# A decoder layer on one core: attention's normalised x is turned by a transposing transfer, and the order of two roots on POOL is exchanged

## The diff under test

From tile 4 on, the normalised x is no longer turned by TensorE. ScalarE splits `x_xn` into 16-bit planes in a part of the buffer `q2` that is free then, SyncE issues a transposing DMA of the planes, and ScalarE joins them into `xcT`, all at the end of the body in which x was normalised. For this VectorE normalises x before the convolution of the next tile rather than at the end of the body, and POOL takes the roots in the order mixer, queries, keys, x's layer norm, feed-forward (before: queries, mixer, keys, feed-forward, x's layer norm). TensorE's third group of queries also waits until the keys have been copied out of bank X2, as the transposes did before.

```diff
+        x_halves = c_flat[:, 2 * D:3 * D].bitcast(U16)
+        x_halvesT = c_flat[:, 3 * D:4 * D].bitcast(U16).rearrange("p (g n) -> p g n", g=2 * DC)
+        M_TURN, C_TURN, X_TURN = 4, 2, 4
...
 # SyncE
+            def turn_x(t):
+                count(sp, s["x_planes"], t - X_TURN + 1)
+                sp.sem_inc(s["sp_waited"].sem, 1)
+                count(sp, s["x_turned"], (t - X_TURN) * 16)
+                sp.sem_inc(s["sp_waited"].sem, 1)
+                sp.dma_start_transpose(x_halvesT, x_halves).then_inc(s["x_turned"].sem, 16)
...
                     turn_c(i)
+                if not isinstance(i, int) or X_TURN <= i < TILES:
+                    turn_x(i)
                 if not isinstance(i, int) or 2 < i < TILES + 2:
                     turn_h(i - 3)
...
 # POOL
             def second(ms, mn, m, xa, xb, f, fb):
+                if m is not None:
+                    m_rms(m)
                 if xa is not None:
                     x_rms(xa)
-                if m is not None:
-                    m_rms(m)
                 if xa is not None:
                     x_khat(xa)
+                if m is not None:
+                    x_norm(m)
                 if f is not None:
                     f_rms(f)
-                if m is not None:
-                    x_norm(m)
                 if mn is not None:
                     m_dt_log(mn)
...
 # ScalarE
+            def x_split_halves(t):
+                after(act, s["x_xn"], t + 1)
+                count(act, s["x_turned"], (t - X_TURN) * 16)
+                sc.copy(x_halves.rearrange("p (g n) -> p g n", g=2),
+                        x_xn[:].bitcast(U16).rearrange("p (n g) -> p g n", g=2)).then_inc(s["x_planes"].sem, 1)
+
+            def x_join_halves(t):
+                count(act, s["x_turned"], (t - X_TURN + 1) * 16)
+                after(act, x_Q[3], t)
+                after(act, s["x_TT"], t)
+                sc.copy(xcT[:, 0:DC, :].rearrange("p c n -> p (c n)").bitcast(U16).rearrange("p (n g) -> p g n", g=2),
+                        x_halvesT.rearrange("p (g c) n -> p g (c n)", g=2)).then_inc(s["x_TT"].sem, 1)
...
-                if xa is not None:
+                if xa is not None and isinstance(xa, int) and xa < X_TURN:
                     x_T_copy(xa)
...
                     x_khat(xa)
+                if m is not None and (not isinstance(m, int) or m >= X_TURN):
+                    x_split_halves(m)
                 if mn is not None:
                     m_tanh_bc(mn)
                 if xa is not None:
                     x_kT_copy(xa)
                 if m is not None:
                     c_join_halves(m)
+                if m is not None and (not isinstance(m, int) or m >= X_TURN):
+                    x_join_halves(m)
...
 # VectorE
                 if mn is not None:
                     m_silu_z(mn)
+                if m is not None:
+                    x_norm(m)
+                if mn is not None:
                     m_conv_bc(mn)
...
                     m_silu_bc(mn)
-                if m is not None:
-                    x_norm(m)
...
 # TensorE
                 elif g == 1:
                     after(pe, s["x_scaled1"], t)
+                elif g == 2:
+                    after(pe, s["x_kT"], t)
...
-                if xa is not None:
+                if xa is not None and isinstance(xa, int) and xa < X_TURN:
                     x_transpose(xa)
```

More of the change, by code:

```diff
@@ L205, in decoder_layer @@
         c_halvesT = c_flat[:, D:2 * D].bitcast(U16).rearrange("p (g n) -> p g n", g=2 * DC)
-        M_TURN, C_TURN = 4, 2
+        x_halves = c_flat[:, 2 * D:3 * D].bitcast(U16)
+        x_halvesT = c_flat[:, 3 * D:4 * D].bitcast(U16).rearrange("p (g n) -> p g n", g=2 * DC)
+        M_TURN, C_TURN, X_TURN = 4, 2, 4
         bank = [ctx.enter_context(nc.psum_tensor(f"bank{n}", [P, 512], F32)) for n in range(8)]
@@ L220, in decoder_layer @@
           m_tap m_convb+m_conva m_tb+m_ta m_bc+m_xs m_G m_Gm+m_Ma m_Xtr m_Xdt m_xd
-          m_Y m_y+m_yf m_sq m_ssy m_v4+m_ry m_out m_x1 m_planes m_turned c_planes c_turned c_xT
+          m_Y m_y+m_yf m_sq m_ssy m_v4+m_ry m_out m_x1 m_planes m_turned c_planes c_turned c_xT x_planes x_turned
           x_hold x_copy x_stats+x_mean x_veps+x_rstd x_xn x_T x_TT x_K+x_V x_kb+x_vb x_ksq x_kv+x_rk+x_kh
@@ L682, in second @@
             def second(ms, mn, m, xa, xb, f, fb):
-                if xa is not None:
-                    x_rms(xa)
                 if m is not None:
@@ L687, in second @@
                 if xa is not None:
+                    x_rms(xa)
+                if xa is not None:
                     x_khat(xa)
+                if m is not None:
+                    x_norm(m)
                 if f is not None:
                     f_rms(f)
-                if m is not None:
-                    x_norm(m)
                 if mn is not None:
@@ L1279, in x_norm @@
             def x_norm(t):
-                after(dve, s["x_T"], t)
+                if isinstance(t, int) and t <= X_TURN:
+                    after(dve, s["x_T"], t)
+                else:
+                    count(dve, s["x_planes"], t - X_TURN)
                 normalise(t, x1[:], x_mv, x_xn, s["x_rstd"], s["x_xn"])
```

## The computation

```python
x = x + mamba2(layernorm(x), W_in, conv_w, conv_b, dt_bias, A_log, D_param, norm_w, W_out)
x = x + cross_attention(layernorm(x), ctx, mask, Wq, bq, Wk, bk, Wv, bv, Wo, qn_w, kn_w)
x = x + bitlinear_ffn(layernorm(x), w_gate, w_up, w_down, ln_weight)

# mamba2 ("the mixer"): projection, causal convolution of 4 taps, silu, chunked scan of 8 heads,
#   gate, root mean square norm over 512, output projection
# cross_attention: 16 query heads and 4 key/value heads of 128
q = rmsnorm((h @ Wq + bq).reshape(b, s, 16, 128))
k = rmsnorm((ctx @ Wk + bk).reshape(b, se, 4, 128))
out = softmax(q @ k.T / sqrt(128) + mask) @ v @ Wo
# bitlinear_ffn: 8-bit activations, ternary weights, h = silu(gate) * up, rmsnorm, down
```

## Baseline

| | |
|---|---|
| time, median of 3 runs | 1201.06 us (1199.09 to 1201.66) |
| profiled execution | 1197.11 us, span 1195.0 us |
| TensorE (PE) matmuls | busy 1130.4 us, 95% of the span |
| TensorE (PEld) weight loads | busy 976.4 us, 82% |
| VectorE (DVE) | 1003.0 us, 84% |
| POOL | 930.7 us, 78% |
| ScalarE (ACT) | 824.2 us, 69% |
| mean granted TensorE clock | 0.984 of full speed |
| chain that ended last | PE 64%, DVE 14%, ACT 8%, issue 7%, POOL 4%, DMA 2% |
| ACT's waits ahead of the copy to xcT, for PE's transposes | 81.9 us in 30 times |
| POOL's waits ahead of the queries' root, for DVE | 88.9 us in 30 times |
| transposing transfer of the context's planes | 2.4 us from issue to landing, 30 times |
| DMA engines' mean busy share | 14.1% on the main queue |

### Its profile

The page is one execution under the profiler, slowest core; times in us unless marked ns, Lnnn a source line. Parts: engine busy times, 40 slices in busy tenths (PEclk is TensorE's granted clock), DMA queues, the critical chain, the costliest instruction groups (busy, mean ns, idle before and its releaser), DMA issues.

```text
span 1195.0 us, 34853 instructions
## 1 busy us (share of the span) xinstructions
PE 1130.4 (95%) x11463; PEld 976.4 (82%) x11463; DVE 1003.0 (84%) x2509; ACT 824.2 (69%) x2095; POOL 930.7 (78%) x1514
## 2 busy tenths in 40 slices
PE   4899999999999999999999999999999999999964
PEld 3678888889888888988888898888889888888743
DVE  4767898898889888888989888898988889888666
ACT  4686677776677776667777666677766667776642
POOL 4788778888777888877888887788888778877551
PEclk8999999999999999999999999999999999999987
DMA  8310111111110101111010111101011110111010
GB/s 292 90 50 24 33 20 31 27 35 35 31 35 22 26 26 35 35 31 35 19 29 26 35 35 31 35 16 32 26 35 35 31 35 13 35 24 27 19 10 22
DMA packets 94952, 44.39 MB, mean 37 GB/s; under 512 B 72000, under 2 KB 93248, under 8 KB 94656
## 3 DMA queue, kind: packets, MB, share of 16 engines
q1 hardware_dynamic: 91984, 43.85, 14.1%
q10 hardware_dynamic: 2928, 0.03, 0.1%
HBM read 23.93 MB, written 4.19 MB: 24 GB/s over the span
## 4 chain that ended last, share of the span: by engine, by line
PE 64%; DVE 14%; ACT 8%; issue 7%; POOL 4%; DMA 2%; DVEq 0%; SPq 0%; POOLq 0%; ACTq 0%
PE bank L1782 18%; PE bank L1672 6%; PE bank L1673 6%; PE bank L1674 6%; PE bank L1842 5%; PE bank L1700 4%; PE bank L1754 4%; PE bank L1709 4%; PE bank L1918 2%; ACT qT L868 2%; PE bank L1689 2%; DVE hh L1362 2%; DVE hh L1369 2%; PE bank L1901 2%; DVE o_lo L1294 2%
## 5 line engine op out<-in xcount | busy, mean ns | idle before, releaser
L1782 PE MATMUL bank<-xcT,wq 128*128 128x128 f32 x2048 | 234.1, 275 | 1.5 <-ACT xcT L843 1.5
L1782 PEld LDWEIGHTS bank<-xcT,wq 128*128 128x128 f32 x2048 | 231.2, 192 | 2.1 <-issue 1.8
L1205 DVE SCALAR_TENSOR_TENSOR xc<-bank,cw,xc 128x124 f32<-128x124 f32 (+2 forms) x576 | 163.8, 339 | 11.4 <-ACT xc L812 2.9
L497 POOL TENSOR_TENSOR rq<-rq,minus_half 128x16 f32<-128x16 f32 x32 | 93.9, 2935 | 88.9 <-DVE rq L1306 88.9
L1672 PE MATMUL bank<-wo_hi,o_hi 128*128 128x256 f32 x512 | 149.1, 291 | 0.0
L1673 PE MATMUL bank<-wo_lo,o_hi 128*128 128x256 f32 x512 | 143.8, 281 | 0.0
L1674 PE MATMUL bank<-wo_hi,o_lo 128*128 128x256 f32 x512 | 143.6, 280 | 0.0
L868 ACT ACTIVATE qT<-bank,bqT 128x128 f32<-128x128 f32 x384 | 109.6, 372 | 41.3 <-PE bank L1782 41.3
L511 POOL TENSOR_TENSOR pr<-pr,mask 128x512 f32<-128x512 f32 x64 | 80.0, 1272 | 30.1 <-DVE pr L1313 30.0
L1672 PEld LDWEIGHTS bank<-wo_hi,o_hi 128*128 128x128 f32 x512 | 96.6, 189 | 0.1
L1673 PEld LDWEIGHTS bank<-wo_lo,o_hi 128*128 128x128 f32 x512 | 96.6, 189 | 0.1
(11 more groups left out here) (239 smaller groups left out, 3388.2 us busy)
## 6 DMA issues: line engine op xcount, KB each, us to landing
x_in<-in_x SPq DMA_DIRECT2D x32, 128.0 KB, 2.1
c_in<-in_ctx SPq DMA_DIRECT2D x32, 128.0 KB, 2.1
x_m<-in_x SPq DMA_DIRECT2D x32, 128.0 KB, 2.2
out<-x SPq DMA_DIRECT2D x32, 128.0 KB, 1.7
wq<-in_L_xattn_Wq SPq DMA_DIRECT2D x1, 2048.0 KB, 14.1
stage<-in_L_xattn_Wo SPq DMA_DIRECT2D x2, 1024.0 KB, 8.1
w_in<-in_L_attn_W_in SPq DMA_DIRECT2D x1, 1024.0 KB, 6.3
qT<-in_L_ffn_w_gate SPq DMA_DIRECT2D x1, 1024.0 KB, 13.4
```

The lines of the kernel that those rows point to most:

```text
L497: g.tensor_tensor(rq[:, 1, :], rq[:, 0, :], minus_half[:, :], ALU.pow).then_inc(s["x_rq"].sem, 1)
L1205: last = v.scalar_tensor_tensor(out=o, in0=src, scalar=cw[:, j, TAPS - 1 - back:TAPS - back], in1=o, op0=ALU.mult, op1=ALU.add)
L1782: last = mm(x_Qbank[g][:, (n % 4) * P:(n % 4 + 1) * P], wq[:, c, n * HD:(n + 1) * HD], xcT[:, c, :], start=(c == 0), stop=(c == DC - 1))
```

## Measured

The edit hardly moved the run time (-0.43%).

The changed kernel takes 1194.09 us (median of 5 runs, 1192.7 to 1196.18), the kernel before 1200.54 us (median of 5 runs beside it, 1197.33 to 1201.66). The recorded ratio is 0.9957, with a 95% interval of 0.9944 to 0.9970, a gain of some 5.2 us; the quotient of the two medians alone would be 0.9946. The profiled execution has a span of 1190.3 us against 1195.0 us.

The account below looks back on a forecast made before the run. TensorE, busy 95% of the span, was taken as the bound. Removing its transposes, 28 laps x 0.22 us = 6.2 us with added work fitting into waits, was to give 1194.7 us, range 1189.0 to 1200.5 us.

Parts of the forecast that it names:

- a gain of 28 laps at 0.22 us, 6.2 us: Whole kernel: about 28 changed laps each lose 0.22 us of TensorE's transposes, 6.2 us, at most 10.6 us.
- The failed step: TensorE's pair of transposes of normalised x: busy about 0.38 us, holding 0.22 us a lap on the path setting the end.
- ScalarE's sooner taps lie off the path: Without copy and wait ScalarE begins taps some 0.5 us sooner; no gain, as it waits for TensorE at the queries.
- The added work costs nothing in the lap: ScalarE's two copies (0.6, 0.8 us) fit its 2.3 us wait; the 2.4 us transfer's join lands over 3 us early.
- The roots' order: POOL, mixer's root before queries': first step 0.2 instead of 0.94 us, keys' root ends near 624.8, TensorE does not stall.
- The strongest way to the other side: Late keys' or x's root: TensorE stalls 0.35 us a lap, kernel near 1205 us; chance of over 0.2% slower 0.14.
- the residual would come 0.9 us sooner: With POOL's new order the residual comes about 0.9 us sooner, so x is normalised near 625.8.
- the next tile's convolution keep its place: VectorE normalises x near 625.8, ahead of the next tile's convolution, which is not delayed.

## Looking back

### Why the time came out as forecast, and not for the reason given

The forecast was 1194.7 us (1189.0 to 1200.5), faster, from a gain of 28 laps at 0.22 us, 6.2 us; measured were 1194.09 us against 1200.54 us beside it, and a gain of some 5.2 us by the ratio (0.9957). 1201.06 us less 6.2 us is 1194.9 us, so the forecast stands 0.2 us below its own sum. The size is right; the step that carries it is wrong, and that the size came out is luck.

**The main cause of the gain is ScalarE's order of work, not TensorE's.** In the kernel before, ScalarE opened each body with a wait for TensorE's two transposes of x and a copy of them, and only then made the convolution's taps. The taps (ScalarE's first term of the convolution) ended 0.09 us after VectorE had come free, and VectorE's convolution started 0.04 us behind their end. With the turn gone from there the taps come 0.40 us sooner against VectorE's maximum over the scores, and VectorE's convolution starts 0.61 us after the start of that maximum, before 0.82 us. The 0.21 us go through to the lap, which fell from 34.91 to 34.67 us. With nothing but a spare copy ahead of the taps in the changed kernel the lap was 34.90 us: the whole gain of the steady lap was gone (time 1200.88 us, 1.0012 of the kernel before). With nothing but two spare transposes on TensorE the lap stayed at 34.66 us (time 1195.58 us, 0.9970 of the kernel before).

**The failed step.** The forecast took the pair of transposes, 0.22 us a lap, as what goes away on the path, and held that ScalarE's sooner taps lie off the path, as ScalarE waits for TensorE again at the queries. It does, but VectorE waits for the taps before that. The 0.22 us stood in the chain of waits, and the chain is one path through each lap. It names what the last event waited for, not what would bind if that piece went. Each lap, TensorE also waits for VectorE's gated product. The timeline of the changed kernel, ahead of the second half of the up projection (PEld are weight loads):

```profile
613.27 0.69 DVE L1400 TENSOR_TENSOR hh<-hh,bank 128x512 f32<-128x512 f32 x1
...
614.01 0.11 PEld L1935 LDWEIGHTS bank<-wuT,f_qT 128*128 128x128 bf16 x2 [0.59 <-DVE hh L1400]
```

and the same load in the changed kernel with the two spare transposes:

```profile
614.37 0.11 PEld L1940 LDWEIGHTS bank<-wuT,f_qT 128*128 128x128 bf16 x2 [0.47 <-DVE hh L1400]
```

The load waits 0.47 us instead of 0.59 us, and it starts 16.12 us after the maximum ahead of the convolution, 16.13 us in the changed kernel (598.25 and 597.88 us), 16.36 us in the kernel before (600.55 to 616.91 us). VectorE's work up to there starts with the convolution, so the transposes can come back and TensorE still meets VectorE at the same time in the lap. The predicted sum was right because two pieces of nearly one size, 0.22 and 0.21 us, ran side by side, and the forecast booked the one that is worth nothing in the steady lap.

**What binds the lap now** is, as the timeline has it, TensorE's scores, VectorE's scaling, POOL's two mask additions, VectorE's second maximum (which waits 0.21 us for them), and then the convolution at once. That this chain is closed was read and not tried: no run made the mask shorter.

**The added work costs nothing in the lap: right.** The kernel before with the turn of x simply left out has the lap of the changed one, 34.67 us. In the changed kernel the copy that joins the turned planes ended at 627.6 us, and the queries that read it began at 632.01 us.

**The roots' order: no stall in the steady lap, right, but no use either.** POOL now takes the mixer's root ahead of the queries'. The first step of the mixer's root, a scale and an addition, did fall from 0.94 to 0.22 us when it no longer met VectorE's 1.22 us product. The Trainium skill, "SBUF — State Buffer", section "SBUF: two separate sides", says that a VectorE operation with two SBUF inputs and a GpSimd (POOL) operation that reads SBUF exclude each other from a shared port pair for the whole instruction, and the one that comes second waits. The step's 0.94 us ended with that product, and its 0.22 us fell where no such product ran: this agrees. But the 2.91 us root and the 1.21 us product then overlapped (617.66 and 618.21 us), and both took what they take elsewhere (a root of 2.90 us at 64.29 us, ahead of the first such product), so here the exclusion did not last for the whole of the root. With the old order back in the changed kernel the lap was 34.69 us and the time 1194.21 us (0.9962 of the kernel before); the new order alone in the kernel before gave a lap of 34.90 us and 1199.15 us (1.0012, interval 0.9998 to 1.0027).

**Left out of the sum: the last laps.** By the trace 26 laps gave 5.9 us (117.25 to 1026.21 us before, 117.43 to 1020.48 us after), and the spans differ by 4.7 us, so the rest of the program took back 1.2 us, 1.0 us of it behind 1020.48 us. In the last lap TensorE has no product of a next tile to cover the keys' root, and with the new order it waits 2.46 us there, before 1.08 us. The net cost of the order is smaller than this 1.4 us: the stretch behind the steady laps took 168.8 us in the kernel before and 169.0 us with the new order alone, 169.8 us in the changed kernel and 169.4 us with the old order back. Where the rest of the 1.0 us comes from stays open; these are single profiled executions.

**The strongest way to the other side**, a late keys' root or a late x that stalls TensorE by 0.35 us a lap, did not come in the steady lap: ScalarE waited 0.28 us for the keys' root, and TensorE did not wait. The forecast had said that the residual would come 0.9 us sooner and the next tile's convolution keep its place: counted from the maximum at the start of the body, the residual came 1.1 us and that convolution 0.1 us sooner.

### What to carry to other kernels

A piece in the chain of waits is worth its length only if no other chain ends close behind it. Before a gain is booked on the engine that is busiest, look at who waits for the operation that is removed: here the engine that made the copy held 1.5 us of taps behind it, and they ended 0.09 us after VectorE had come free. To tell two such causes apart, put back one engine's share alone, as work that nobody reads.

### What the runs showed that was not expected

- TensorE, busy for 34.45 of the 34.67 us of a lap of the changed kernel by the profile, took up two more transposes, 0.22 us in the chain of waits, with no change of the lap (34.66 us). Its busy time hides slack: the load ahead of the up projection waits 0.47 to 0.59 us in it.
- POOL's root of 128x16 takes 2.91 us in a steady lap of the changed kernel, but 3.60 us in the last one, where it began at 1102.62 us inside VectorE's two-input product (1102.24 to 1103.46 us); in the other laps it began ahead of that product and lost nothing. The rows, of the changed kernel:

```profile
1102.24 1.22 DVE L1404 TENSOR_TENSOR hh<-hh,lnw 128x1024 f32<-128x1024 f32 x1
...
1102.62 3.60 POOL L508 TENSOR_TENSOR rq<-rq,minus_half 128x16 f32<-128x16 f32 x1
```

- With the two transposes that nobody waits for, the steady laps took no longer, and the laps behind them 3.1 us more in the one profiled execution: 1.2 us in a lap where one VectorE write took 1.40 instead of 0.29 us, and 1.5 us where the granted clock was 0.53 instead of 1.00. Without these transposes but with the spare copy on ScalarE the clock fell too, to 0.76 for a stretch of the last laps. What brings the lower clock is not shown.
